# A recommendation tower on one core: the Gram products in four pieces of 16 groups a round in place of eight of 8

### Which function is being tuned?

```python
e = jnp.stack([tbl_f[ids[:, f]] for f in range(26)], axis=1)
combined = jnp.concatenate([e, x[:, None, :]], axis=1)
z = jnp.einsum('bfd,bgd->bfg', combined, combined)[:, triu_i, triu_j]
h = jnp.concatenate([z, x], axis=1)
h = jnp.maximum(h @ W_top1 + b_top1, 0.0)
h = jnp.maximum(h @ W_top2 + b_top2, 0.0)
y = h @ W_top3
```

### Which lines change?

`GRAM_Q` goes from 8 to 16, so a tile has two pieces, not four. In START two blocks of the first layer stand ahead of each piece; in AHEAD two half lookups, that is a whole lookup, do. The lists of the first and the last round are rewritten alike: in the first, both weight splits follow the first piece and the transposes of the second tile stand ahead of the second piece; in the last, two steps of the first layer follow each piece. An eviction is 416 columns wide in place of 208.

```diff
-GRAM_Q = 8
+GRAM_Q = 16
...
         for r in range(GR):
-            START += layer1s[r:r + 1] + grams_of(0, r)
+            START += layer1s[2 * r:2 * r + 2] + grams_of(0, r)
...
         for r in range(GR):
-            AHEAD += look_up(r // 2, r % 2, 1) + grams_of(1, r) + (layer3s + of(0, "dense parts") if r == 1 else [])
+            AHEAD += look_up(r, 0, 1) + look_up(r, 1, 1) + grams_of(1, r) + (layer3s + of(0, "dense parts") if r == 0 else [])
...
-        FIRST = (FILL + grams_of(0, 0) + weights(0) + grams_of(0, 1) + weights(1) + fetch(2, 3) + grams_of(0, 2)
-                 + rows_of(1, 0) + grams_of(0, 3) + weights(2) + weights(3) + fetch(4, 5)
+        FIRST = (FILL + grams_of(0, 0) + weights(0) + weights(1) + fetch(2, 3)
+                 + rows_of(1, 0) + grams_of(0, 1) + weights(2) + weights(3) + fetch(4, 5)
...
         for r in range(GR):
-            LAST += grams_of(1, r) + of(0, "layer1 step", [N_P], [r])
+            LAST += grams_of(1, r) + of(0, "layer1 step", [N_P], [2 * r, 2 * r + 1])
```

### What did one profiled run look like?

One profiled execution on the slowest core, in us unless ns is written; L12 is line 12 of the kernel. 1 busy time (PEld: TensorE's weight loads), 2 busy tenths in 40 slices (PEclk: granted clock), 3 DMA queues, 4 the chain that ended last, 5 costly groups with the idle time before them and its releaser, 6 DMA issues.

```text
span 385.0 us, 14666 instructions
## 1 busy us (share of the span) xinstructions
PE 336.1 (87%) x6320; PEld 316.9 (82%) x6320; DVE 289.3 (75%) x1157; ACT 149.7 (39%) x257; POOL 263.0 (68%) x263
## 2 busy tenths in 40 slices
PE   0387757899998999899998989899998999899957
PEld 0376656899998989798998979798998999899846
DVE  5499974999469957899489937898589946972341
ACT  2266035243433444353525334443426342344512
POOL 5777777778777787777777877777777877750000
PEclk9999886989999999999999999999999999999969
DMA  4966353243125322233224312333225222210000
GB/s 115 336 194 176 126 142 110 55 96 71 44 59 87 81 59 58 74 88 84 52 73 94 71 49 56 79 86 84 54 70 98 65 51 57 65 48 5 2 2 3
DMA packets 25441, 31.00 MB, mean 81 GB/s; under 512 B 7745, under 2 KB 19521, under 8 KB 25377
## 3 DMA queue, kind: packets, MB, share of 16 engines
q0 software_dynamic: 8192, 16.79, 17.1%
q1 hardware_dynamic: 14224, 11.10, 11.7%
q10 hardware_dynamic: 2960, 2.17, 2.1%
HBM read 30.03 MB, written 0.01 MB: 78 GB/s over the span
## 4 chain that ended last, share of the span: by engine, by line
PE 71%; DVE 19%; DMA 4%; issue 3%; ACT 3%; SPq 0%
PE tr_ps L360 31%; DVE onehot L522 13%; PE gram_ps L385 12%; PE tr_ps L371 6%; PE tower_ps L407 6%; PE tower_ps L409 5%; PE tower_ps L408 5%; DMA work<-in_lookup_tbl 3%; DVE table_lo L491 3%; PE tower_ps L463 2%; DVE work L537 2%; PE tower_ps L403 1%; ACT vecs L596 1%; ACT work L596 1%; PE tr_ps L407 1%
## 5 line engine op out<-in xcount | busy, mean ns | idle before, releaser
L334 POOL DMA_INDIRECT rows<-in_tbl,idx x256 | 262.2, 1024 | 79.9 <-issue 76.5
L522 DVE TENSOR_SCALAR onehot<-ids_bc,row_no 128x256 fp32r<-128x256 int16 x640 | 195.3, 378 | 16.4 <-PE tr_ps L360 13.6
L360 PE MATMUL tr_ps<-onehot,table_hi 128*128 128x256 f32 x640 | 163.8, 295 | 23.9 <-DVE table_lo L491 18.5
L360 PE MATMUL tr_ps<-onehot,table_lo 128*128 128x256 f32 x640 | 157.4, 285 | 0.0
L360 PEld LDWEIGHTS tr_ps<-onehot,table_hi 128*128 128x128 f32 x640 | 124.2, 194 | 27.4 <-issue 18.8
L360 PEld LDWEIGHTS tr_ps<-onehot,table_lo 128*128 128x128 f32 x640 | 124.4, 194 | 0.0
L596 ACT ACTIVATE vecs<-tr_ps 128x512 f32<-128x512 f32 (+1 forms) x80 | 69.0, 876 | 82.9 <-PE tr_ps L360 72.0
L596 ACT ACTIVATE work<-gram_ps 128x208 f32<-128x208 f32 x64 | 34.6, 540 | 84.7 <-PE gram_ps L385 82.5
L537 DVE STREAM_TRANSPOSE work<-work 128x32 f32<-128x32 f32 x416 | 52.6, 192 | 9.9 <-ACT work L596 9.9
L385 PE MATMUL gram_ps<-vecs 128*26 128x26 f32 x4096 | 54.1, 192 | 6.5 <-issue 4.6
L385 PEld LDWEIGHTS gram_ps<-vecs 128*26 128x26 f32 x4096 | 44.6, 104 | 18.0 <-issue 5.6
(11 more groups left out here) (55 smaller groups left out, 248.7 us busy)
## 6 DMA issues: line engine op xcount, KB each, us to landing
work<-in_lookup_tbl SPq DMA_DIRECT2D x8, 512.0 KB, 5.8
rows<-in_tbl,idx POOLq DMA_INDIRECT x256
ids_bc<-in_lookup_ids SPq DMA_DIRECT2D x7, 384.0 KB, 7.0
ids_bc<-in_lookup_ids SPq DMA_DIRECT2D x7, 256.0 KB
dense_next<-in_x_cols SPq DMA_DIRECT2D x8, 128.0 KB
raw_w<-in_lookup_tbl SPq DMA_DIRECT2D x2, 512.0 KB, 9.3
raw_w<-in_w_rows ACTq DMA_DIRECT2D x3, 256.0 KB, 4.9
ids_bc<-in_lookup_ids ACTq DMA_DIRECT2D x2, 256.0 KB, 7.2
```

The lines of the kernel that those rows point to most:

```text
L334: pool.indirect_dma_start(out=rows[s][:, f, :], out_offset=None, in_=tables[IN_SLOT[f]][:, :], in_offset=bass.IndirectOffsetOnAxis(ap=idx[ ...
L360: last = nc.tensor.matmul(tr_ps[n % 2][:, t, 0:NCOL], part[:, 2 * p + t, d * KD + k, :], onehot[:, step % RING, k, t, :], start=first_k an ...
L522: made = nc.vector.tensor_scalar(onehot[:, step % RING, k, t, :], ids_bc[:, 2 * p + t, :], row_no[:, d * KD + k:d * KD + k + 1], None, ALU ...
```

### How long did it take before?

| | |
|---|---|
| Median of three runs | 386.1 us (384.74 to 386.13) |
| Profiled execution: its own time, its span | 386.82 us, 385.0 us |
| PE (TensorE matmul) busy | 336.1 us, 87% |
| PEld (weight load) busy | 316.9 us, 82% |
| DVE (VectorE) busy | 289.3 us, 75% |
| POOL (GpSimd) busy | 263.0 us, 68% |
| ACT (ScalarE) busy | 149.7 us, 39% |
| Chain that ended last | PE 71%, DVE 19%, DMA 4%, issue 3%, ACT 3% |
| Mean granted TensorE clock | 0.969 |

### What happened to the run time?

Run time went up by 2.0%.

The changed kernel takes 393.9 us (391.4 to 395.1, four runs) against 386.1 us before: 1.020 times the time, with a 95% interval of 1.014 to 1.026. It is slower, by 7.7 us. The profiled execution took 394.1 us, with a span of 392.3 us against 385.0.

The account below looks back on a forecast made before the run. The prediction took TensorE to bound the kernel, VectorE in short stretches. Returns saved less longer evictions and lost savings, 5.7 - 1.4 - 1.2 = 3.1 us off 386.1, gave 383.0 us, range 379.8 to 386.3.

Parts of the forecast that it names:

- Bound by TensorE, with short stretches in which VectorE holds it: Where the change acts, TensorE was taken to bound the kernel, VectorE only in short stretches; arithmetic stays, switching goes.
- discount a gain: Saved returns ahead of TensorE's wait for the third block's bank, or where it meets VectorE, count as lost: 1.2 us.
- 208 columns more should add 0.2 us: 1.4 us over seven round ends: At each round end TensorE idles while the last piece is evicted; the doubled eviction was to lengthen that.
- the slope, 0.95 ns: Eviction cost per column, from an eviction that grew from 0.63 to 1.12 us between 512 and 1,024 columns.
- 30 returns, 5.7 us at most: TensorE's returns from Gram pieces to layer blocks and half lookups, four fewer a full round, about 0.19 us each.
- The way to the other side: VectorE behind in four lookup steps without a piece, plus longer eviction: six rounds 0.3 us longer, 388 us; slower 0.11.
- The ring of five one-hot steps: VectorE's one-hot buffering for lookups, which should bridge four steps without a piece between; no size of its own.

### Why was the prediction wrong?

**The main cause.** The last piece of a round is evicted by one copy of 416 columns in place of 208, and everybody stands behind that copy: VectorE's transposes of the samples need it directly, and TensorE needs the lookup eviction that ScalarE does after it. With the order of all matmuls left as changed, but the second tile evicted by 208 columns at a time, the kernel took 383.9 us in place of 393.9. Those 10.0 us (by the medians of two series) more than explain the 7.7 us of loss.

The page "Perfetto Trace Analysis" of the Trainium skill, section "Optimizing Scalar/DVE Operations", has the remedy: "If Scalar/Vector aren't saturated, but are causing bubbles on other engines, breaking up instructions may allow work to be completed sooner." The runs agree: ScalarE was 36% busy, and breaking up the copy was worth 10.0 us.

**How a third of a microsecond becomes 10.** The eviction is 0.34 us longer, and the 10.0 us come to about 1.4 us for each of seven round ends. One part goes through the clock: TensorE was idle for 1.7 to 2.3 us at a round's end in place of 1.3 to 1.7, and behind four of the seven round ends the granted clock stood near 0.6 for the next four microseconds, a part of them at 1.2 GHz, so that a lookup took 4.6 us in place of 3.8 and VectorE waited for it. With short idle matmuls that ended within the wait the clock held and the kernel took 389.3 us: 4.6 us of the 10 came back. The other 5.4 us are put down to the later release itself, which is argued and not shown, as no run delays VectorE alone: with the idle matmuls VectorE still waited 4.7 us for the evictions of six rounds, as in the changed kernel (4.4 us), against 1.6 us with narrow ones. That is 3.1 us seen in the waits; where the remaining 2.3 us go stays open.

On the clock the page "TensorE: Matmul & The Clock Gate" of the Trainium skill, section "A second HAM failure mode: psum-queue depth-cycling", tells of a kernel in which short and frequent idle spells of TensorE between groups of matmuls made its clock swing between the two levels. The trace agrees behind four of seven round ends, with one idle spell a round: at one of them the granted clock was 0.95 and then 0.60 behind a spell of 1.68 us. Behind the other three, spells of 1.70 to 2.29 us left it up.

**"Bound by TensorE, with short stretches in which VectorE holds it": the step that failed first.** The stretches aren't short. In the trace of the kernel before, VectorE has no idle time from the samples of a round's end until the splits of the first layer, some 20 us of a round of 42. Its share of busy time, 75%, hid that, as its idle time lies in the other half of the round. The forecast used this only to discount a gain. It works the other way as well: in the kernel after, the chain that ended last runs through this stretch, so that a later start of VectorE there makes the round later.

**"208 columns more should add 0.2 us: 1.4 us over seven round ends": both sizes failed.** The eviction grew by 0.34 us, 1.6 ns a column; the forecast took the slope, 0.95 ns, from another copy with another layout. More important, the cost was counted once, as TensorE's wait, with no term for VectorE's and none for the granted clock. It was 10.0 us, 4.6 of them by the clock.

**"30 returns, 5.7 us at most": mis-sized.** The forecast took 0.19 us for each time that TensorE comes back from a piece, and 30 such returns less. With long pieces in the first tile alone the kernel took 384.1 us, 1.8 us less than the 385.95 us of before in the same series; with them in both tiles and narrow evictions in the second 383.9 us. So the returns gave about 2 us, and those between half lookups nothing that can be told. Part of the reason is in the traces: before, a whole lookup with its two short pieces took 5.47 us, that is 1.69 us more than the 3.78 us of the lookup, the return between them included; after, in six rounds, the one long piece behind the first lookup took 1.60 to 1.75 us by itself. What the missing return gives, the longer piece takes: its row of 128 small matmuls isn't fed without gaps.

**The way to the other side.** As the way to a slower kernel the forecast named longer rounds by VectorE falling behind in four lookup steps in a row, and the longer eviction beside it, at 388 us. The lookups weren't it: they stand in the same order in the kernel with narrow evictions, at 383.9 us. The eviction was, at 393.9 us. The ring of five one-hot steps did bridge four steps, as the forecast held.

### What carries over to other kernels?

The last eviction of a round, which two engines wait for, should be narrow: split it, so that all but its last part runs under the matmuls. Before making pieces larger, look up each engine's longest stretch without idle time and ask what releases its start; a mean busy share doesn't tell it. Then read the granted clock behind every wait that the change lengthens.

### What did the runs show of the hardware?

- TensorE's waits at the round ends before, 1.34 to 1.66 us by the timeline, left the granted clock up in six of seven rounds; behind those after, 1.68 to 2.29 us, it fell to about 0.6 in four of seven, and the longest wasn't one of the four. With narrow evictions the transposes were slow (1.62 and 1.74 us) behind two of seven waits of 1.34 to 1.66 us; with one more copy on ScalarE and waits of 1.60 to 1.92 us they were slow behind none. So the length of the wait alone doesn't tell. With twelve short matmul passes in the wait the transposes behind it took 1.06 us, the time of the upper level, at all seven round ends.
- A long row of 26-column matmuls has gaps of its own. TensorE's weight loads in one piece after (timeline; start us, us, engine, line, form, count, idle time before): 105 of the 128 follow one another, and the rest stall twice for nothing that the profile names.

```profile
116.31 0.96 PEld L385 LDWEIGHTS gram_ps<-vecs 128*26 128x26 f32 x105
117.45 0.29 PEld L385 LDWEIGHTS gram_ps<-vecs 128*26 128x26 f32 x20 [0.18 <-issue]
117.94 0.14 PEld L385 LDWEIGHTS gram_ps<-vecs 128*26 128x26 f32 x3 [0.20 <-issue]
```

- The Gram eviction costs 0.53 us at 208 columns and 0.87 us at 416, more than a lookup eviction of 512 columns (0.63 us).
